# Delta-rule attention in a ViT layer: all 128 triangles inverted together on VectorE, one problem per partition, instead of pair by pair on TensorE

## The chip, the cores and the metric

The kernel runs on one core of one Trainium2 chip. The metric is the time of one execution in device microseconds (us). Two timed runs of the kernel before gave 203.38 and 203.75 us, median 203.56. PE is TensorE, DVE is VectorE, ACT is ScalarE, POOL is GpSimd, SP is the engine that issues most DMAs.

## The reference, cut to what matters

16 images give 16 sequences of 37 tokens (36 patches and a class token) of width 256. One layer follows: gated delta-rule attention with 8 heads (keys and queries 128 wide, values 64 wide), a residual and a layer norm, an int8-quantized linear layer, a residual and a layer norm.

```python
beta = sigmoid(x @ Wb) * 2.0
alpha = exp(-exp(A_log) * softplus(x @ Wa + dt_bias))
q = l2norm(silu(causal_conv4(x @ Wq)));  k = l2norm(silu(causal_conv4(x @ Wk)));  v = silu(causal_conv4(x @ Wv))
def step(state, q_t, k_t, v_t, a_t, b_t):              # for t in 0..36, per sequence and head
    retained = einsum('bhvk,bhk->bhv', state, k_t)
    state = a_t * (state - b_t * retained * k_t) + b_t * v_t * k_t
    o_t = einsum('bhvk,bhk->bhv', state, q_t)
out = out * rsqrt(mean(out * out) + 1e-5) * o_norm_w * silu(x @ Wg)
y = layernorm(x + out @ Wo);  result = layernorm(y + int8_linear(y))
```

Neither kernel runs the scan over t. For each of the 16 x 8 = 128 pairs of sequence and head the recurrence becomes a unit lower triangular system of 37 x 37: its entries are products k_t . k_s with decay and beta. The output is (inverse of the triangle) applied to the values and to the decayed products k . q.

## The kernel before, in words

Tokens are kept transposed (hT: 256 features on 2 x 128 partitions, 592 tokens free). The eight heads are four pairs v = 0..3. Per pair there are five conv chunks c (k and q of each head, and v for both). A chunk is projected on PE (`project`, L1258, two halves of 296 tokens, fp32), copied by ACT to a padded tile xp (`copy_xp`, L429), started by ACT (`tap0`, L438), given three more taps by DVE (`tap`, L698) and put through SiLU by ACT (`silu`, L454).

Eight sequence pairs (NCP) are stacked: sequence 2n sits on partitions 0 to 39, sequence 2n+1 on 64 to 103. Per head and pair, 16 small matmuls make the scores k.k and k.q together (`scores`, L1315). `scan` (L740) makes the decay factors from alpha, which `spread_alpha` (L1300, L1303) replicated on PE. `decayed` (L750) multiplies. The triangle is inverted in two levels. The 10 x 10 blocks on the diagonal are solved by back substitution on DVE (`sub_product` L817, `sub_difference` L822, nine steps) after `gather` (L1348) and `replicate` (L1332) brought their entries to PSUM. The rest takes a product with the off-diagonal part and three rounds (`z_product` L1358, `p_product` L1368, `inverse_round` L1383 with `w_round` L863 on DVE). `output` (L1394) applies it to v. ACT squares and copies the result (L478, L484), DVE reduces (`o_norm`, L871, L874), POOL takes the power -0.5 (`o_scale`, L356) and multiplies (`o_normed`, L364). `o_trans` (L1402), `gated` (L881) and the out projection (`first_out`, `third_out`, `last_out`, L1414 to L1426) end the attention.

The order on every engine is written out by hand as a list of calls: four pairs overlap, so the inverse and the output of pair v run beside the projections and convs of later pairs. Engines meet by semaphores, and each engine executes its list strictly in order. SP issues the loads of inputs and weights in the first 20 us and then only waits for the stores of the result. POOL, outside its start, has only powers and `o_normed`, until the last stage. The last stage after the attention (layer norm, quantizing, int8 linear layer, layer norm, stores; from L1156 on DVE) is the same code in both kernels.

Of the kernel before, what the change touches and what calls it, by code (L numbers as in the profile page):

```python
# [57 lines left out]
C_ID = 0  # L58
C_IDB = C_ID + P
C_ME = C_IDB + CW  # L60
C_MD = C_ME + TP
C_LOC = C_MD + TP
C_DB = C_LOC + BL
C_END = C_DB + NB * TP

ZEROED = NC + 2 + 4 + 1 + 6


def rows_of(n):

    return P if n < NT - 1 else TAIL
# [7 lines left out]
def vit_layer(nc, xT, wlin, wq, wk, wv, wg, wab, wo, pos, vecs, taps, adt, onw, consts, sels, wffn, fvec, out):  # L79
    with ExitStack() as ctx:  # L80
        def sb(name, shape, dt=F32):
            return ctx.enter_context(nc.sbuf_tensor(name, shape, dt))

        def bank2(name):
            return ctx.enter_context(nc.psum_tensor(name, [P, 2, 512], F32))
# [27 lines left out]
        ebeta = sb("ebeta", [ROWS, NCP * H])  # L113
        ebeta1 = sb("ebeta1", [ROWS, NCP * H])
        rbeta = sb("rbeta", [ROWS, NCP * H])
        beta = sb("beta", [ROWS, NCP, H])

        expA = sb("expA", [PARA + H, 1])
        negA = sb("negA", [PARA + H, 1])
        zabs, zexp, zln, zpos, zsp = [sb(n, [PARA + H, HTOK]) for n in ("zabs", "zexp", "zln", "zpos", "zsp")]  # L120
        alpha = sb("alpha", [PARA + H, CW])
        rest = [sb(f"rest{j}", [PARA + H, CW]) for j in range(2)]
        mid = sb("mid", [PARA + H, CW], BF16)
        parts = sb("parts", [ROWS, 2, CW], BF16)
# [10 lines left out]
        dec = [sb(f"dec{h}", [ROWS, CW]) for h in range(2)]
        E = [[sb(f"E{p}{h}", [ROWS, NCP, 2, TP]) for h in range(2)] for p in range(2)]
        xgd = sb("xgd", [ROWS, 2 * NCP, BL])
        xgc = sb("xgc", [ROWS, 2 * NCP, BL])
        n2r = sb("n2r", [ROWS, 2 * NCP])
        n2 = sb("n2", [ROWS, 2 * NCP])  # L140
        rk2 = sb("rk2", [ROWS, 2 * NCP])
        cs = sb("cs", [ROWS, 2 * NCP])
        kn = [sb(f"kn{p}", [ROWS, 2 * NCP]) for p in range(2)]
        eq = sb("eq", [ROWS, 2, 2, NCP])
        half_c = sb("half_c", [ROWS, 2 * NCP])
        mhalf_c = sb("mhalf_c", [P, NCP])
        spr = [sb(f"spr{h}", [ROWS, NCP, NR]) for h in range(2)]
        tri = sb("tri", [ROWS, 2, NCP, BL])
        tric = sb("tric", [ROWS, 2, NCP, BL])
        tmp = sb("tmp", [ROWS, 2, NCP, BL])  # L150
        T0 = [sb(f"T0{h}", [ROWS, NCP, TP]) for h in range(2)]
        Zm = [sb(f"Zm{h}", [ROWS, NCP, TP]) for h in range(2)]
        Pm = [sb(f"Pm{h}", [ROWS, NCP, TP]) for h in range(2)]
        R = sb("R", [ROWS, NCP, 2, VD])
        W = [sb(f"W{h}", [ROWS, NCP, TP]) for h in range(2)]
# [1539 lines left out]
```

## Time and profile before

| what | us |
|---|---|
| median of 2 runs | 203.56 |
| profiled execution, its own time | 194.89 |
| its span, first to last instruction | 193.1 |
| PE busy in the span | 168.9 |
| DVE busy | 138.0 |
| ACT busy | 76.4 |
| POOL busy | 48.4 |
| first `stats` of the last stage starts | 173.6 |

The profile gives, for one execution, the busy time of each engine, the granted TensorE clock, the chain of work that ended last, groups of instructions by line, and DMA queues. A granted clock of 1.00 is 2.4 GHz and 0.50 is 1.2 GHz.

### The profile page before, as it was taken

The page shows a single profiled execution, that of the slowest core. Times are in us where ns is not written, and L with a number is a line of the kernel's source. Part 1 is how long each engine was busy: PE and PEld are TensorE (multiplying, and loading weights), DVE is VectorE, ACT ScalarE, POOL GpSimd, SP SyncE. Part 2 cuts the span into 40 slices and gives each one's busy share as a digit, 9 for nine tenths or more (in the row PEclk, how much of TensorE's full clock was granted, in tenths as well). Part 3 has the DMA queues.
Part 4 walks back from the last instruction along what each step waited for, and adds up shares of the span by engine and source line. Part 5 has one row for each costly group of instructions (what it writes and reads, how often), then busy time and mean ns, then how long its engine had stood idle before and what let it go on. Part 6 is the DMA issues. An engine that isn't in the chain of part 4 may idle for free.

```text
span 193.1 us, 6426 instructions
## 1 busy us (share of the span) xinstructions
PE 168.9 (87%) x2688; PEld 125.1 (65%) x2688; DVE 138.0 (71%) x344; ACT 76.4 (40%) x148; POOL 48.4 (25%) x54
## 2 busy tenths in 40 slices
PE   7999994499999799999999999999979999990520
PEld 3777672267757578677789567789768888870310
DVE  0112049977999999999999759999898375038592
ACT  2000784664747383464952023480024204005702
POOL 8100000000600007000410005601860266607251
PEclk9999999559999999999999759999996999998555
DMA  5999920000000000000000000000000000000003
GB/s 132 312 324 295 379 86 0 0 0 3 2 5 0 3 0 3 3 0 3 5 3 3 3 3 0 3 5 5 3 3 3 3 3 3 2 2 0 0 0 126
DMA packets 7027, 8.37 MB, mean 43 GB/s; under 512 B 1439, under 2 KB 5487, under 8 KB 6999
## 3 DMA queue, kind: packets, MB, share of 16 engines
q1 hardware_dynamic: 6373, 7.87, 12.8%
q8 instruction: 21, 0.34, 0.8%
q10 hardware_dynamic: 626, 0.10, 0.3%
q14 instruction: 7, 0.06, 0.1%
HBM read 7.36 MB, written 0.61 MB: 41 GB/s over the span
## 4 chain that ended last, share of the span: by engine, by line
PE 63%; DVE 11%; SPq 9%; issue 8%; DMA 4%; POOL 3%; DVEq 0%; POOLq 0%; ACT 0%; ACTq 0%
PE PA L1258 18%; PE PR L1332 4%; PE PY L1383 4%; DVE conv L698 4%; PE PS L1383 4%; DMA onw_sb<-onw 4%; PE PS L1315 3%; PE PR L1324 3%; PE PA L1340 3%; PE PY L1315 3%; PE PR L1348 3%; PE PR L1416 2%; PE PY L1358 2%; POOL x_sb L399 2%; PE PY L1394 2%
## 5 line engine op out<-in xcount | busy, mean ns | idle before, releaser
L698 DVE SCALAR_TENSOR_TENSOR conv<-xp,tap_sb,conv 128x592 f32<-128x592 f32 x60 | 48.8, 826 | 0.4
L429 ACT ACTIVATE xp<-PA 128x296 f32<-128x296 f32 x40 | 16.7, 420 | 46.1 <-PE PA L1258 45.2
L350 POOL TENSOR_TENSOR kn<-n,half_c 104x16 f32<-104x16 f32 x4 | 12.5, 3135 | 74.8 <-DVE n L766 74.8
L356 POOL TENSOR_TENSOR onrm<-omean,mhalf_c 104x8 f32<-104x8 f32 x8 | 13.0, 1635 | 50.9 <-DVE omean L874 45.7
L1258 PE MATMUL PA<-hT,wq_sb 128*128 128x296 f32 x64 | 19.5, 433 | 0.9 <-ACT xp L429 0.9
L1258 PE MATMUL PA<-hT,wk_sb 128*128 128x296 f32 x64 | 19.8, 444 | 0.0
L438 ACT ACTIVATE conv<-xp,tap_sb 128x592 f32<-128x592 f32 x20 | 15.5, 782 | 0.2
L1258 PEld LDWEIGHTS PA<-hT,wq_sb 128*128 128x128 f32 x64 | 11.6, 194 | 5.5 <-issue 2.5
L1258 PEld LDWEIGHTS PA<-hT,wk_sb 128*128 128x128 f32 x64 | 12.0, 198 | 4.8 <-issue 1.7
L454 ACT ACTIVATE KQ<-conv 128x592 f32<-128x592 f32 x16 | 11.0, 706 | 1.5 <-DVE conv L698 1.3
L817 DVE TENSOR_TENSOR tmp<-PR,tri 104x144 f32<-104x144 f32 (+8 forms) x36 | 8.6, 238 | 3.8 <-PE PR L1332 2.1
L1258 PE MATMUL PA<-hT,wv_sb 128*128 128x296 f32 x32 | 11.0, 477 | 0.0
L822 DVE TENSOR_TENSOR tri<-tri,tmp 104x144 f32<-104x144 f32 (+8 forms) x36 | 9.7, 270 | 0.5
L364 POOL TENSOR_TENSOR ogn<-osb,onrm 104x512 f32<-104x512 f32 x8 | 9.3, 1174 | 1.5 <-PE PA L1402 1.3
L1266 PE MATMUL PA<-hT,wg_sb 128*128 128x296 f32 x32 | 9.3, 423 | 0.0
L464 ACT ACTIVATE gateT<-PA 128x296 f32<-128x296 f32 x8 | 3.3, 418 | 13.9 <-PE PA L1266 13.9
L863 DVE TENSOR_TENSOR W<-Pm,PY 104x320 f32<-104x320 f32 x12 | 5.7, 479 | 4.2 <-PE PY L1383 4.2
L1258 PEld LDWEIGHTS PA<-hT,wv_sb 128*128 128x128 f32 x32 | 6.4, 216 | 3.4 <-issue 2.0
L1332 PE MATMUL PR<-spr,cst 40*40 40x488 f32 x32 | 8.5, 657 | 0.0
L1239 PE MATMUL PA<-x_sb,wlin_sb 128*128 128x288 f32 x24 | 8.4, 432 | 0.0
L1239 PE MATMUL PS<-x_sb,wlin_sb 128*128 128x288 f32 x24 | 8.3, 429 | 0.0
L863 DVE TENSOR_TENSOR W<-Pm,PS 104x320 f32<-104x320 f32 x12 | 5.8, 481 | 2.7 <-PE PS L1383 2.7
(174 smaller groups left out, 328.9 us busy)
## 6 DMA issues: line engine op xcount, KB each, us to landing
x_sb<-xT SPq DMA_DIRECT2D x12, 144.0 KB, 3.3
wk_sb<-wk SPq DMA_DIRECT2D x4, 256.0 KB, 6.4
wq_sb<-wq SPq DMA_DIRECT2D x4, 256.0 KB, 6.6
wlin_sb<-wlin SPq DMA_DIRECT2D x6, 128.0 KB, 3.3
wv_sb<-wv SPq DMA_DIRECT2D x4, 128.0 KB, 6.5
wg_sb<-wg SPq DMA_DIRECT2D x4, 128.0 KB, 6.4
wo_sb<-wo SPq DMA_DIRECT2D x1, 512.0 KB, 6.6
out_rows<-res SPq DMA_DIRECT2D x1, 384.0 KB, 2.6
```

What stands on the lines that cost most here:

```text
L350: gp.tensor_tensor(kn[v % 2][:, :], n2[:, :], half_c[:, :], ALU.pow).then_inc(kn_made, 1)
L356: gp.tensor_tensor(onrm[h][:, :], omean[h][:, :], mhalf_c[0:ROWS, :], ALU.pow).then_inc(onrm_made[h], 1)
L429: act.activation(dst[:, half * HSEQ:(half + 1) * HSEQ, 0:T], PA[:, half, 0:HTOK].rearrange("p (n t) -> p n t", t=T), ACT.Copy).then_inc(xp ...
L438: act.activation(conv[c][:, :].rearrange("p (n t) -> p n t", t=T), xp[c][:, 0:NSEQ * TP].rearrange("p (n t) -> p n t", t=TP)[:, :, 0:T], A ...
L454: act.activation(dst, src, ACT.Silu).then_inc(silu_done[c], 1)
L698: dve.scalar_tensor_tensor(y_c, xp[c][:, j:j + NSEQ * TP].rearrange("p (n t) -> p n t", t=TP)[:, :, 0:T], tap_sb[:, i:i + 1], y_c, ALU.mul ...
L863: dve.tensor_tensor(W[h][:, :, :], Pm[h][:, :, :], HOME[h][0:ROWS, 0, 0:NCP * TP].rearrange("p (n t) -> p n t", t=TP), ALU.subtract).then_ ...
L1239: mm = pe.matmul((PA, PS)[m][:, half, 0:HPATCH], wlin_sb[:, j, m * P:(m + 1) * P], x_sb[:, half, j, :], start=(j == 0), stop=(j == NF - 1))
L1258: mm = pe.matmul(PA[:, half, 0:HTOK], wt[:, w, k, h * KD:(h + 1) * KD], hT[:, k, half * HTOK:(half + 1) * HTOK], start=(k == 0), stop=(k = ...
L1315: mm = pe.matmul(SC[h][s * SEAT:s * SEAT + TP, n, 0:2 * TP], KQ[h][:, 2 * n + s, 0, :], KQ[h][:, 2 * n + s, :, :].rearrange("p x t -> p (x ...
L1332: mm = pe.matmul(PR[r, h, 0:NCP * NR], cst[r, C_MD:C_MD + TP], spr[h][r, :, :].rearrange("p n r -> p (n r)"), start=True, stop=True)
L1383: mm = pe.matmul(HOME[h][r, 0, n * TP:(n + 1) * TP], Zm[h][r, n, :], moving[r, n, :], start=True, stop=True)
```

## The change

The order of the work is turned around. All eight key chunks are projected and convolved first, then queries and values (`CHUNKS`). Each head's k.k scores go from PSUM to an SBUF tile `XK` with tokens on partitions (ACT, `copy_kk`). SP stores them pair of heads by pair of heads to DRAM and loads them back as `KKp`, in which each of 128 partitions holds one 40 x 40 problem. The gates alpha and beta also reach that layout by four DMAs. One scan of 1,600 elements on DVE makes the decay of all problems (`Dp`), which is stored to DRAM too and loaded token by token as `decS` for the k.q products. DVE then forms the inverse of all 128 triangles in 36 steps, each one product and one subtraction on 128 partitions, both with all operands in SBUF. The inverse goes through DRAM back to `XK`, rows 0 to 27 ahead of rows 28 to 39. Then PE makes `m_product` and `output` of all eight heads, 16 small matmuls each.

Gone are `gather`, `replicate`, `z_product`, `p_product`, the rounds, the block substitution, the replication of alpha, and their selector constants. POOL takes over five of the 20 conv chunks entirely (chunks 4, 10, 13, 16, 19: a first tap, three scaled taps and three additions each). The k norms become one power of 37 elements on 128 partitions. The output steps of all heads (square, reduce, power, scaling, transposes, gating, out projection) come after the inverse. Weights for v and gates load in one DMA each; out weights come behind the gate layout DMAs.

```diff
+CHUNKS = ([("k", h) for h in range(H)]
+          + [c for p in range(NPAIR) for c in (("q", 2 * p), ("q", 2 * p + 1), ("v", p))])
+BY_POOL = (4, 10, 13, 16, 19)
+XROWS = 28
+XSPLIT = (0, 2 * NCP, HN)
...
+            def store_keys(p):
+                m = slice(2 * p * NCP, 2 * (p + 1) * NCP)
+                sp.wait_ge(kk_copied, 2 * p + 2)
+                sp.dma_start(kk_d[:, m, :], XK[:, m, :]).then_inc(kk_stored, 16)
+            def load_keys(p):
+                sp.wait_ge(kk_stored, 16 * (p + 1))
+                for s in range(2):
+                    sp.dma_start(problems(KKp, p, s),
+                                 kk_d[s * SEAT:s * SEAT + TP, 2 * p * NCP:2 * (p + 1) * NCP, :].rearrange("t m c -> m t c")).then_inc(kk_landed, 16)
+            def load_decay():
+                sp.wait_ge(dec_stored, 16)
+                for s in range(2):
+                    sp.dma_start(decS[s * SEAT:s * SEAT + TP, :, :],
+                                 dec_d[s * SEAT:(s + 1) * SEAT, :, :].rearrange("m t c -> t m c")).then_inc(dec_landed, 16)
+            store_keys(0)
+            load_keys(0)
+            store_decay()
+            store_keys(1)
+            load_keys(1)
+            load_decay()
+            for p in range(2, NPAIR):
+                store_keys(p)
+                load_keys(p)
+            sp.wait_ge(inv_step, 2 * XROWS - 1)
+            sp.dma_start(x_d[:, 0:XROWS, :], Xp[:, 0:XROWS, :]).then_inc(x_stored, 16)
...
+            sp.wait_ge(inv_step, 2 * T - 1)
+            sp.dma_start(x_d[:, XROWS:TP, :], Xp[:, XROWS:TP, :]).then_inc(x_stored, 16)
+            sp.wait_ge(x_stored, 16 * 2)
+            for g in range(2):
+                for s in range(2):
+                    m = slice(XSPLIT[g], XSPLIT[g + 1])
+                    sp.dma_start(XK[s * SEAT + XROWS:s * SEAT + TP, m, :],
+                                 x_d[s * SEAT:(s + 1) * SEAT, XROWS:TP, :][m].rearrange("m t c -> t m c")).then_inc(x_landed[g], 16)
...
+            def scaled_tap(i, j):            # POOL
+                gp.tensor_scalar(prod[:, :].rearrange("p (n t) -> p n t", t=T), seats(xp[b][:, j:j + NSEQ * TP])[:, :, 0:T],
+                                 tap_sb[:, i * KS + j:i * KS + j + 1], None, ALU.mult).then_inc(prod_made, 1)
+            def added_tap(i, j):             # POOL
+                gp.tensor_tensor(conv[b][:, :], conv[b][:, :], prod[:, :], ALU.add).then_inc(conv_tap[i], 1)
+            def k_norm():
+                gp.wait_ge(norm_step, 1)
+                gp.tensor_tensor(kabs[:, :], n2[:, :], half_c[:, :], ALU.pow).then_inc(kabs_made, 1)
...
+            def inverse_product(m):
+                r, c = T - 1 - m, m + 1
+                dve.wait_ge(inv_step, 2 * m + 1)
+                dve.tensor_tensor(upd[:, 0:r * c].rearrange("p (r c) -> p r c", c=c),
+                                  KKp[:, m, m + 1:T].unsqueeze(2).broadcast_to([P, r, c]),
+                                  Xp[:, m:m + 1, 0:c].broadcast_to([P, r, c]), ALU.mult).then_inc(inv_step, 1)
+            def inverse_update(m):
+                r, c = T - 1 - m, m + 1
+                dve.wait_ge(inv_step, 2 * m + 2)
+                dve.tensor_tensor(Xp[:, m + 1:T, 0:c], Xp[:, m + 1:T, 0:c],
+                                  upd[:, 0:r * c].rearrange("p (r c) -> p r c", c=c), ALU.subtract).then_inc(inv_step, 1)
...
+            def m_product(h):
+                pe.wait_ge(x_early, 32)
+                pe.wait_ge(x_landed[min(h // 2, 1)], 32)
+                pe.wait_ge(e_made, h + 1)
+                for n in range(NCP):
+                    for s in range(2):
+                        r = slice(s * SEAT, s * SEAT + TP)
+                        mm = pe.matmul(PM[h % 2][r, n * TP:(n + 1) * TP], XK[r, h * NCP + n, :], E[h][r, n, :], start=True, stop=True)
```

The written order on DVE is: the taps of chunks 0 to 3, 5 to 9 and 11 with the scan among them; then, after the wait for all keys, `key_squares`, `key_reciprocals`, `key_scales`, `decayed_keys` and `scaled_keys` (1,369 elements each) and `inverse_start` among six taps of chunks 12 and 14; then the 36 steps with nine more taps, eight `q_norm` and eight `decayed_queries` among the first sixteen; then the output steps. On POOL: chunk 4, five of the seven operations of chunk 10, `k_norm`, the two left of chunk 10, chunks 13, 16 and 19, then `o_scale` and `o_normed` of heads 0 to 7 in pairs. ACT, on which each chunk costs two copies, a first tap and a SiLU, takes its own first tap for the other 15 chunks.

## Rows read from the trace of the kernel before

**Rows 1.** The page, parts 1 and 2: busy time; granted clock in 40 slices, in tenths.
```profile
PE 168.9 (87%) x2688; PEld 125.1 (65%) x2688; DVE 138.0 (71%) x344; ACT 76.4 (40%) x148; POOL 48.4 (25%) x54
...
PEclk9999999559999999999999759999996999998555
```

**Rows 2.** The page, part 4: the chain that ended last, by engine.
```profile
PE 63%; DVE 11%; SPq 9%; issue 8%; DMA 4%; POOL 3%; DVEq 0%; POOLq 0%; ACT 0%; ACTq 0%
```

**Rows 3.** The chain in order of time: start us, us, what, matmul records.
```profile
26.72 0.75 DVE wo_sb L889
...
68.86 1.19 PE PA L1258 x4
...
85.56 0.74 PE PS L1383 x32
...
92.86 1.02 PE PS L1394 x32
...
113.86 1.22 PE PY L1383 x32
...
170.96 0.43 PE PR L1426 x2
...
173.59 0.43 DVE st L1156
```

**Rows 4.** Groups by line and shape: busy us, mean ns | idle before.
```profile
L698 DVE SCALAR_TENSOR_TENSOR conv<-xp,tap_sb,conv 128x592 f32<-128x592 f32 x60 | 48.8, 826 | 0.4
L429 ACT ACTIVATE xp<-PA 128x296 f32<-128x296 f32 x40 | 16.7, 420 | 46.1 <-PE PA L1258 45.2 <-DVE conv L698 0.9
L438 ACT ACTIVATE conv<-xp,tap_sb 128x592 f32<-128x592 f32 x20 | 15.5, 782 | 0.2
L356 POOL TENSOR_TENSOR onrm<-omean,mhalf_c 104x8 f32<-104x8 f32 x8 | 13.0, 1635 | 50.9 <-DVE omean L874 45.7 <-PE PA L1402 5.2
...
L454 ACT ACTIVATE KQ<-conv 128x592 f32<-128x592 f32 x16 | 11.0, 706 | 1.5 <-DVE conv L698 1.3
...
L329 POOL MEMSET xp<- 128x643 f32 x5 | 2.9, 633 | 0.3 <-POOLq L1689 0.3
...
L494 ACT ACT_TABLE_LOAD x1 | 1.3, 1283 | 0.0
```

**Rows 5.** All engines in order of time: ACT's first copy of a projection, and what released it.
```profile
18.48 0.42 ACT L429 ACTIVATE xp<-PA 128x296 f32<-128x296 f32 x1 [12.12 <-PE PA L1258]
```

**Rows 6.** DVE's instructions in order of time: start us, us, operation, shapes.
```profile
49.58 2.32 DVE L698 SCALAR_TENSOR_TENSOR conv<-xp,tap_sb,conv 128x592 f32<-128x592 f32 x3
...
142.40 0.24 DVE L817 TENSOR_TENSOR tmp<-PR,tri 104x80 f32<-104x80 f32 x1
142.68 1.05 DVE L822 TENSOR_TENSOR tri<-tri,tmp 104x80 f32<-104x80 f32 x1
...
145.97 0.19 DVE L817 TENSOR_TENSOR tmp<-PR,tri 104x32 f32<-104x32 f32 x1
146.19 0.19 DVE L822 TENSOR_TENSOR tri<-tri,tmp 104x32 f32<-104x32 f32 x1
```

**Rows 7.** POOL's instructions in order of time.
```profile
49.85 3.33 POOL L350 TENSOR_TENSOR kn<-n,half_c 104x16 f32<-104x16 f32 x1 [44.32 <-DVE n L766]
...
142.58 2.04 POOL L364 TENSOR_TENSOR ogn<-osb,onrm 104x512 f32<-104x512 f32 x2 [1.34 <-PE PA L1402]
```

**Rows 8.** DMA: packets, MB, share of 16 engines' span; an issue's us to landing.
```profile
q1 hardware_dynamic: 6373, 7.87, 12.8%
...
q10 hardware_dynamic: 626, 0.10, 0.3%
...
out_rows<-res SPq DMA_DIRECT2D x1, 384.0 KB, 2.6
```

**Rows 9.** Busy time of engines in two windows, then granted clock (PEclk).
```profile
34.00:36.00 2.00, 0.00 (x0) 0.00 (x0) 1.97 (x4) 0.34 (x1) 0.00 (x0) 0.50 0.00 0
44.00:45.00 1.00, 1.00 (x6) 0.51 (x6) 1.00 (x2) 0.00 (x0) 0.00 (x0) 0.93 0.07 16
```

More of the change, by code:

```diff
@@ L135, in vit_layer @@
[L135 to L144, printed above, removed]
@@ new lines, in _ @@
+            tap(6, 1)
+            tap(5, 3)
+            tap(7, 1)
+            tap(6, 2)
+            tap(7, 2)
+            tap(6, 3)
+            tap(7, 3)
+            make_beta()
+            tap(8, 1)
+            out_weights()
+            tap(8, 2)
+            ffn_weights()
+            tap(8, 3)
+            tap(9, 1)
+            tap(9, 2)
+            tap(9, 3)
+            tap(11, 1)
+            tap(11, 2)
+            tap(11, 3)
+            key_squares()
+            tap(12, 1)
@@ new lines, in _ @@
+            key_reciprocals()
+            tap(12, 2)
+            key_scales()
+            decayed_keys()
+            tap(12, 3)
+            scaled_keys()
+            tap(14, 1)
+            tap(14, 2)
+            inverse_start()
+            tap(14, 3)
+            inverse_product(0)
+            q_norm(0)
+            inverse_update(0)
+            decayed_queries(0)
+            inverse_product(1)
+            decayed_queries(1)
+            inverse_update(1)
+            q_norm(1)
+            inverse_product(2)
@@ new lines, in ab, with project @@
+            def ab(half):
+                pe.wait_ge(h_step, 7 + 2 * half)
+                take(4 + half, zab_made, half + 1)
+                for k in range(DC):
+                    mm = pe.matmul(PAB[half][0:2 * H, 0:HTOK], wab_sb[:, k, :], hT[:, k, half * HTOK:(half + 1) * HTOK],
+                                   start=(k == 0), stop=(k == DC - 1))
+                mm.then_inc(ab_done, 1)
+            def project(i, half):
+                wt, landed, at = weights_of(i)
+                pe.wait_ge(landed, 16)
+                j = (2 * i + half) % 4
+                take(j, xp_copied, 2 * i + half + 1)
+                for k in range(DC):
+                    mm = pe.matmul(B[j][:, 0:HTOK], wt[:, k, at:at + P], hT[:, k, half * HTOK:(half + 1) * HTOK],
+                                   start=(k == 0), stop=(k == DC - 1))
+                mm.then_inc(proj_done, 1)
@@ new lines, in residual @@
+            def residual(n):
+                t = slice(n * P, n * P + rows_of(n))
+                if n == 0:
+                    pe.wait_ge(wo_ready, 1)
+                    pe.wait_ge(eq_made, H)
+                if n < NT - 1:
+                    pe.wait_ge(e_made, H)
+                else:
+                    pe.wait_ge(m_copied, H)
+                for c in range(DC):
+                    pe.matmul(PX[n][:, c * P:(c + 1) * P], hT[:, c, t], ident[:, :], start=(c == 0 and n % 2 == 0), stop=False)
@@ new lines, in _ @@
+            read[2] = (h_step, 7)
+            read[1] = (h_step, 9)
+            read[3] = (h_step, 9)
+            ab(0)
+            project(0, 0)
+            ab(1)
+            project(0, 1)
+            project(1, 0)
+            project(1, 1)
+            project(2, 0)
+            project(2, 1)
+            project(3, 0)
+            project(3, 1)
+            project(4, 0)
+            project(4, 1)
+            project(5, 0)
+            project(5, 1)
+            key_scores(0)
+            key_scores(1)
```

1903 lines of the change are left out of this document (802 added, 1101 removed).

## The prediction, on record before the changed kernel ran

> **What bounds the kernel now.** I read the page's busy lines first [rows 1]: PE is busy 168.9 of 193.1 us and DVE 138.0, so both are nearly full and neither alone explains the end. The chain of waits decides: 63% of it is PE and 11% DVE [rows 2], so PE's written order sets the end up to 173.6 us, where the first layer norm starts [rows 3]. The last stage takes 193.1 - 173.6 = 19.5 us and is not touched. The start is the second loss: DVE makes no tap before 27.5 us, because it waits for the out weights until 26.7 [rows 3].
>
> **The measure.** All sums are in the profiled execution's span, 193.1 us (its own time is 194.89). The runs' median is 203.56, so I multiply a span by 203.56 / 193.1 = 1.054.
>
> **What the change removes.** On PE the rounds, block products, gathers and replications go. PE keeps 20 chunks of two projections at 1.19 us [rows 3], 48 us, and is no longer the bound. This gain is worth only what the new chain leaves, so I walk that chain.
>
> **1. Keys.** ACT's first copy ends at 18.9 us now [rows 5]; two short gate projections go ahead of the first, so it stays near there. A chunk costs PE 2.4 us; ACT 0.84 + 0.78 + 0.71 = 2.3 us; DVE three taps at 0.77 us from start to start (2.32 for three) [rows 3, 4, 6]. The out-weights wait is gone, so taps start near 22. By the last key score ACT has 10 chunks' copies (8.4), nine first taps (7.0), eight SiLUs (5.7), the gate chain (one table load 1.3 [rows 4], an exponential of 1,332 elements 1.6 at the SiLU's rate, four short ones: about 4.5), two gate copies (0.8) and eight score copies of 0.43: 29.8 us from 18.4, so 48.2. Two waits come on top: 1.5 us while the first chunks arrive, and chunk 4. Its copies end near 34.5 and POOL's seven operations follow. Two-input ones lie between the 1.02 us of a 104x512 one (2.04 for two [rows 7]) and 592/512 of that, 1.18; I take 1.12. A POOL operation with one tensor and a scalar isn't in the trace; it lies between a memset of 643 columns, 0.63 [rows 4], and 1.12; I take 0.75, nearer to the memset since it too has one stream less. That is 4 x 0.75 + 3 x 1.12 = 6.4 us, plus DVE's taps in between (point 4), about 10.7 in all. ACT, in order, waits for it with key 5's SiLU and everything behind. The fourth score copy ends near 48 and the eighth near 54.
>
> **2. Through DRAM.** A store or load takes 2.6 us to land [rows 8]. Small runs of 160 bytes: q10 moved 626 packets averaging 160 bytes in 0.3% of 16 x 193.1 us, 15 ns each; q1's 6,373 packets of 1.2 KB cost 62 ns each [rows 8]. I take 15, the row of like size, and keep 62 as the upper end. SP works in order: key store 1 at 48.1, landed 50.7; its two loads and the two decay loads are issued by 52.5. The decay load is 5,120 runs, 320 per engine, 4.8 us, and key store 2 queues behind it: landed 59.5. Then load 2 and store 3 (0.9 + 2.6) to 63.0, load 3 (0.9 + 2.6) to 66.5. DVE is through its taps at about 63 and waits for this. So the block is not hidden, and each nanosecond per run counts.
> By the Trainium skill (DMA: Bandwidth & Descriptors, § Why a DMA increments its semaphore by 16 and not by 1) a transfer runs on the largest number of engines up to 16 that divides its slowest dimension, here 40, so on 10. No row shows it; at 15 ns the decay load would be 7.7 us and the sum below 2.9 us longer.
>
> **3. Scaling.** From 66.5: the squares 0.2, five taps 3.9, reciprocals and scales 0.6, two products of 1,369 elements at 1.5 = 7.7. Beside it `k_norm`: 16 columns took 3.33 us [rows 7], so 37 take 7.7. `inverse_start` and one tap: inversion starts at 75.4. POOL's chunks stand still behind `k_norm` from about 63 on.
>
> **4. The inverse.** Step m has (36 - m)(m + 1) elements, twice; over 36 steps 16,872. An 80-element operation takes 0.24 and a 32-element one 0.19, and the dependent next starts 0.03 to 0.04 later [rows 6]: 0.157 + 0.035 + 1.04 ns per element. 72 x 0.192 + 16,872 x 1.04 ns = 31.4 us. Nine taps (7.0), eight k.q products (3.3) and eight small scalings (0.9) stand among them: 42.6 us.
> Then the collision. At 142.68 the subtraction with both inputs in SBUF took 1.05 us where the product of the same size, with one input in PSUM, took 0.24; POOL's two-input operation ran from 142.58 [rows 6, 7]. So such a DVE operation waits for POOL's whole operation, less its own start-up of about 0.2. The power at 49.85 did not hold three taps up (2.32 for three). Every inverse step and every tap has two SBUF inputs, and 23 POOL operations (2 of chunk 10 and 21 of chunks 13, 16, 19) fall into this stretch: 13 x 0.75 + 10 x 1.12 = 21.0, less 23 x 0.2, less 2 for those that meet k.q products from PSUM: 14.4 us. Ends: 0, if one-input POOL operations and taps don't collide; 21.0 + 13 x 0.37 = 25.8, if each costs 1.12 in full. The inverse ends at 75.4 + 42.6 + 14.4 = 132.4.
> By the Trainium skill (SBUF — State Buffer, § SBUF: two separate sides) the pair of ports is an exclusive lock between a GpSimd operation and a DVE one with two SBUF inputs; the row agrees (1.05 against 0.24).
>
> **5. The inverse back to PE.** Rows 0 to 27 are stored 7.1 us ahead of the end (the last nine steps: 2,760 x 1.04 ns + 18 x 0.24). Store 3.8 (2.0 + 573 KB at q1's 319 GB/s [rows 8]), 3,584 runs 3.4, load about 2.6: over at +2.7. The late store queues behind its runs and lands at +3.9, its first loads at +6.6. PE starts at 139.0.
>
> **6. The tail, now for all eight heads.** PE has stood idle and its clock has fallen: with PE idle the granted clock was 0.50 at 34 to 36 us, and 0.93 at 44 to 45 with PE busy [rows 9]; a group of 32 records then takes 1.22 instead of 0.74 [rows 3]. To the first power: 1.22 x 2 + 1.7 + square 0.6 + reduce 0.7 + 0.6 = 6.0. Then POOL: per head a power 1.64 [rows 4] and 1.02 to scale, 0.1 between: 22.0 for eight. PE's own tail (8 x 0.74 + 8 x 1.02 + 8 x 0.51 + 21 x 0.43, about 27) fits beside it if the clock returns after some 9 us. After the last scaling: transposes 1.0, gating 0.8, five out products 2.1: 3.9. So 139.0 + 31.9 = 170.9, plus 19.5 = 190.4. The chain of before spends 8%, 15 us, in gaps that nothing explains [rows 2]; my spacings hold most, I add 4. **Span 194.4, time 205.**
>
> **The rivals.** (A) **POOL and DVE run side by side.** Then point 4 loses 14.4 and point 1 about 4: span 176, 185.5 us. For it: the power in [rows 7] cost the taps nothing. Against it: the 1.05 us row [rows 6].
> (B) **Small runs are slow**, slower than before. Place: SP's in-order chain, in which key store 2 stands behind the decay load. Price: at 62 ns, +15 there, +10.5 on the early inverse rows, +2.5 on keys and late rows: span 222, 234 us; at half way 219. Since DVE already waits at 15 ns, it decides from the first nanosecond, and 2% slower is reached at about 20 ns. For: no row has a destination scattered over token rows. Against: q10's rows are as short and cost 15.
> (C) **The clock stays low in the tail**, slower. PE's last 15 us of tail work at 1.65 times is +10, the last out products +2: span 206, 217.5. For: the last three slices stand at 0.5 with PE's work thin [rows 1]. Against: in the tail PE is busy 9 us out of 10.
> (D) It doesn't do what it says, e.g. POOL's operations cost the upper end: +9 and +2 more in point 1, span 206, 217.
>
> **How the numbers follow.** Forecast 0.45 (own range 196 to 214; of it 0.12 faster, 0.23 same, 0.10 slower), A 0.20, B 0.13, C 0.12, D 0.10 (of it 0.03 same). About 2% (199.5 to 207.6) is what can be told from no change. Faster 0.32, same 0.26, slower 0.42. Range 188 to 224: below, most of a partly missing collision; above, B at half way, C and D.
>
> **What would show it.** The last key load lands near 66 and DVE stands before it. In the stretch 76 to 132, inverse operations beside POOL's adds of 592 last about 1 us more than their neighbours. DVE's 72 steps add up to 31 us outside that. PE idles with a clock of 0.50 before about 139. POOL is gapless for 22 us in the tail. I am wrong if the key stage ends far from 54 on ACT, if steps beside POOL show 0.3 to 0.5 us, or if PE and not POOL is the tail's chain.

## The result and the profile after

| | kernel before | changed kernel |
|---|---|---|
| median of the runs, us | 197.86 (10 runs) | 200.98 (11 runs) |
| range, us | 195.01 to 203.75 | 199.71 to 201.94 |
| profiled span, us | 193.1 | 198.6 |

The ratio is 1.026, 95% interval 1.022 to 1.031: the changed kernel is slower. It compares the fast runs of both kernels, and leaves out five slower ones of the kernel before, above 198 us. I had forecast 205 us, slower as the likeliest sign (0.42), from a span of 194.4. The span came out at 198.6, 4.2 us longer. The time came out 4 us shorter all the same, because I had multiplied by 1.054, from two runs of the kernel before that lay above most of its later ones. The two errors cancel by luck, so the steps below count for more than the total.

The page of the changed kernel, parts 1, 2 and 4: busy time, granted clock in 40 slices, the chain by engine.

```profile
PE 143.1 (72%) x1680; PEld 112.5 (57%) x1680; DVE 124.9 (63%) x233; ACT 79.2 (40%) x159; POOL 107.8 (54%) x87
...
PEclk9999999996699985558856969579555558999555
...
PE 28%; POOL 23%; DVE 17%; DMA 13%; issue 8%; ACT 5%; SPq 3%; POOLq 1%; DVEq 0%; ACTq 0%
```

PE lost 26 us of work and DVE 13, and the kernel still got longer: no engine is even 75% busy. In [rows 1, 2] one engine, PE, was the chain. Now the chain goes from engine to engine. Three places of it decide, and the experiments take them one by one.

**Place 1, the keys through DRAM.** SP's queue in order of time (start us, us to issue):

```profile
48.92 0.32 SPq L310 DMA_DIRECT2D kk_d<-XK  x1
51.60 0.99 SPq L315 DMA_DIRECT2D KKp<-kk_d  x2
52.71 4.18 SPq L326 DMA_DIRECT2D decS<-dec_d  x2
56.93 4.04 SPq L310 DMA_DIRECT2D kk_d<-XK  x1
64.25 0.86 SPq L315 DMA_DIRECT2D KKp<-kk_d  x2
65.15 0.47 SPq L310 DMA_DIRECT2D kk_d<-XK  x1
68.60 0.85 SPq L315 DMA_DIRECT2D KKp<-kk_d  x2
```

The two decay loads hold SP for 4.18 us. The key store behind them, 0.32 us long when the queue is free, takes 4.04 us to issue. DVE then waits for the last load, and POOL for DVE (DVE and POOL in order of time):

```profile
72.90 0.19 DVE L852 TENSOR_SCALAR n<-KKp 128x37 f32<-128x37 f32 x1 [8.27 <-DMA KKp<-kk_d]
...
73.17 6.84 POOL L414 TENSOR_TENSOR kabs<-n,half_c 128x37 f32<-128x37 f32 x1 [5.29 <-DVE n L852]
```

**Place 2, the inverse beside POOL's conv chunks.** Rows of all engines in order of time, from 95 us on; those of PE and ACT are left out:

```profile
95.35 0.82 DVE L847 SCALAR_TENSOR_TENSOR conv<-xp,tap_sb,conv 128x592 f32<-128x592 f32 x1
95.68 1.78 POOL L410 TENSOR_TENSOR conv<-conv,prod 128x592 f32<-128x592 f32 x1 [0.17 <-POOL prod L401]
96.10 1.64 DVE L882 TENSOR_TENSOR upd<-KKp,Xp 128x252 f32<-128x252 f32 x1
97.44 1.93 POOL L393 TENSOR_SCALAR conv<-xp,tap_sb 128x592 f32<-128x592 f32 x1
...
97.66 1.33 DVE L847 SCALAR_TENSOR_TENSOR conv<-xp,tap_sb,conv 128x592 f32<-128x592 f32 x1
...
98.91 0.41 DVE L889 TENSOR_TENSOR Xp<-Xp,upd 128x252 f32<-128x252 f32 x1
```

The step of 252 elements takes 1.64 us beside POOL's two-input addition, and ends 0.28 us after it; the other one of that size takes 0.41. The tap beside POOL's one-input operation takes 1.33, not 0.82. Over the 36 steps there are ten holds beside additions (nine of 1.11 to 1.24 us, one of 0.85) and eleven beside one-input operations (nine of 0.41 to 0.50, two of 0.16). They make 15.8 us, 11.6 of it in the steps and 4.2 in the taps among them. (The expectations below say 16.2, which takes in a tap ahead of the first step, and count 11 and 11.)

**Place 3, the tail.** Windows: stretch, its length, busy us of PE, weight loads, DVE, ACT and POOL (with instructions), then the granted clock, the share of DMA and GB/s:

```profile
138.00:144.00 6.00, 0.34 (x11) 0.37 (x13) 0.32 (x2) 0.00 (x0) 0.00 (x0) 0.53 0.72 112
144.00:150.00 6.00, 6.00 (x150) 6.00 (x148) 0.85 (x2) 2.49 (x6) 0.64 (x1) 0.50 0.11 10
150.00:156.00 6.00, 6.00 (x149) 6.00 (x147) 2.10 (x4) 2.44 (x6) 5.38 (x5) 0.50 0.01 3
156.00:164.00 8.00, 8.00 (x140) 7.34 (x136) 2.36 (x6) 3.65 (x8) 4.94 (x5) 0.50 0.01 3
164.00:170.00 6.00, 6.00 (x84) 4.66 (x82) 1.98 (x5) 2.31 (x5) 4.69 (x4) 0.86 0.01 3
```

PE stands from 136.1 to 143.7, and then works without a pause for more than 20 us at 0.50, which is 1.2 GHz. POOL, which I took for the pace of this stage, waits inside it:

```profile
149.36 1.67 POOL L420 TENSOR_TENSOR onrm<-omean,mhalf_c 104x8 f32<-104x8 f32 x1 [23.28 <-DVE omean L914]
...
161.63 2.04 POOL L427 TENSOR_TENSOR ogn<-osb,onrm 104x512 f32<-104x512 f32 x2 [2.32 <-PE B L1313]
```

### The profile page after: what moved, and what is told of

The parts are those of the page before. It is cut to its first block, busy times and chain, and to the rows that moved or that the text cites. A ratio compares the mean times of both kernels' runs of the same rounds, so it can differ in the third digit from the quotient of the medians.

```text
span 198.6 us, 4197 instructions
## 1 busy us (share of the span) xinstructions
PE 143.1 (72%) x1680; PEld 112.5 (57%) x1680; DVE 124.9 (63%) x233; ACT 79.2 (40%) x159; POOL 107.8 (54%) x87
## 4 chain that ended last, share of the span: by engine, by line
PE 28%; POOL 23%; DVE 17%; DMA 13%; issue 8%; ACT 5%; SPq 3%; POOLq 1%; DVEq 0%; ACTq 0%
DVE upd L882 8%; POOL prod L401 7%; DMA kk_d<-XK 7%; PE B L1304 6%; PE B L1207 6%; POOL conv L410 6%; DVE Xp L889 5%; PE B L1294 4%; PE B L1240 4%; POOL kabs L414 3%; PE B L1331 3%; DMA XK<-x_d 3%; POOL conv L393 2%; SPq L326 2%; DMA KKp<-kk_d 2%
## 5 line engine op out<-in xcount | busy, mean ns | idle before, releaser
L401 POOL TENSOR_SCALAR prod<-xp,tap_sb 128x592 f32<-128x592 f32 x15 | 29.8, 1987 | 0.9
L410 POOL TENSOR_TENSOR conv<-conv,prod 128x592 f32<-128x592 f32 x15 | 24.1, 1610 | 2.5 <-POOL prod L401 1.7
L882 DVE TENSOR_TENSOR upd<-KKp,Xp 128x36 f32<-128x36 f32 (+17 forms) x36 | 23.5, 652 | 0.8
L550 ACT ACTIVATE xp<-B 128x296 f32<-128x296 f32 x40 | 15.8, 417 | 13.4 <-PE B L1240 8.3
L1240 PE MATMUL B<-hT,wq_sb 128*128 128x296 f32 x64 | 20.7, 476 | 0.0
L1269 PE MATMUL B<-Qt,Kt 128*40 128x40 f32 x256 | 7.9, 231 | 16.8 <-DVE x_sb L895 10.4
L889 DVE TENSOR_TENSOR Xp<-Xp,upd 128x36 f32<-128x36 f32 (+17 forms) x36 | 16.9, 470 | 0.8
L1240 PE MATMUL B<-hT,wk_sb 128*128 128x296 f32 x64 | 16.7, 417 | 0.0
L1240 PEld LDWEIGHTS B<-hT,wq_sb 128*128 128x128 f32 x64 | 13.6, 221 | 4.5 <-issue 1.7
L1304 PE MATMUL B<-R,wlin_sb 40*40 40x64 f32 x256 | 13.6, 288 | 0.0
L1304 PEld LDWEIGHTS B<-R,wlin_sb 40*40 40x40 f32 x256 | 12.4, 167 | 0.7 <-issue 0.6
```

Of the source, the lines that this page charges most:

```text
L401: gp.tensor_scalar(prod[:, :].rearrange("p (n t) -> p n t", t=T), seats(xp[b][:, j:j + NSEQ * TP])[:, :, 0:T], tap_sb[:, i * KS + j:i * KS ...
L410: gp.tensor_tensor(conv[b][:, :], conv[b][:, :], prod[:, :], ALU.add).then_inc(conv_tap[i], 1)
L550: act.activation(dst[:, half * HSEQ:(half + 1) * HSEQ, 0:T], B[(2 * i + half) % 4][:, 0:HTOK].rearrange("p (n t) -> p n t", t=T), ACT.Copy ...
L882: dve.tensor_tensor(upd[:, 0:r * c].rearrange("p (r c) -> p r c", c=c), KKp[:, m, m + 1:T].unsqueeze(2).broadcast_to([P, r, c]), Xp[:, m:m ...
L889: dve.tensor_tensor(Xp[:, m + 1:T, 0:c], Xp[:, m + 1:T, 0:c], upd[:, 0:r * c].rearrange("p (r c) -> p r c", c=c), ALU.subtract).then_inc(i ...
L1240: mm = pe.matmul(B[j][:, 0:HTOK], wt[:, k, at:at + P], hT[:, k, half * HTOK:(half + 1) * HTOK], start=(k == 0), stop=(k == DC - 1))
```

## The experiments

All but one edit the changed kernel (median 200.98 us). The theory: keys through DRAM, then the inverse held up by POOL, then a tail at half clock, one behind the other. The rivals stand in each expectation. Ratios are to the kernel before.

### Small matmuls against the cold clock

```diff
             gates(1, 3)
+            pe.wait_ge(gate_silu, 8)
+            for i in range(34):
+                pe.matmul(B[2][:, :], warm[:, 0:P], warm[:, :], start=True, stop=True)
             m_product(0)
```

> 34 matmuls of 128x512 that nothing reads are put on TensorE before the first product against the inverses, where TensorE otherwise waits for the last steps and for the way back. In the changed kernel the granted clock is 0.50 from 138 us to about 165, through all the delta matrices, and the tail on GpSimd starts with a matmul result. Theory (the tail is slow because TensorE enters it at 1.2 GHz after its waits): the clock is 1.00 from the first product on, GpSimd's waits for the output matmuls (2.32 and 1.31 us) and half of the 5.7 us from the first product to the first power go, and the time falls by 4 to 7 us. Rival (GpSimd's own work is the bound of the tail, 27 us with only 3.6 us of waits for TensorE): the clock rises and the time falls by under 3 us. Second rival: the matmuls run past the landing of the inverses and push the first product back, slower by 2 to 4 us.

Measured: 193.84 us, 7.1 less (ratio 0.991, 0.987 to 0.995). PE in order of time and two windows of this kernel:

```profile
137.15 7.29 PE L1421 MATMUL B<-warm 128*128 128x512 bf16 x33 [0.74 <-ACT gateT L589]
144.77 1.42 PE L1294 MATMUL B<-x_sb,XK 40*40 40x40 f32 x64 [0.34 <-issue]
...
150.00:156.00 6.00, 5.26 (x196) 5.05 (x190) 2.81 (x6) 4.08 (x8) 6.00 (x6) 1.00 0.02 5
156.00:164.00 8.00, 8.00 (x153) 6.58 (x151) 4.83 (x10) 3.13 (x6) 8.00 (x7) 1.00 0.01 3
```

The product starts 1.1 us later than without the matmuls, and yet POOL's stretch from first power to last scaling falls from 27.0 to 20.9 us, gapless (6.00 and 8.00 busy). The clock was worth 6.2 us there and 1.6 between product and first power. The first rival falls; the second is right that the product comes later, but by less than the clock gives back.

### The decay loads last on SP

```diff
-            load_decay()
             for p in range(2, NPAIR):
                 store_keys(p)
                 load_keys(p)
+            load_decay()
```

> The two loads of the decay blocks (5,120 short runs in all) are issued on SP's queue behind all the key stores and key loads, not between the first and the second pair of heads. Theory (key stores 2 to 4 waited for SP, which stood 4.18 and 4.04 us at the issue behind the decay loads, and their data queued behind the decay data): the last key load lands at 63 to 67 us and not at 72.9, the decay blocks land before the scaling needs them, VectorE's inverse starts 4 to 8 us earlier and the time falls by 4 to 8 us. Rival A (it only trades places: the scaling needs the decay blocks as much as the keys): the last of either lands at about 72 us as before, time within 1 us. Rival B (the inverse starts earlier but then meets more of GpSimd's late chunks and the wait for the last one, and ends when it did): the inverse starts 5 us earlier and lasts 4 to 5 us longer, the time falls by under 2 us.

Measured: 195.11 us, 5.9 less (ratio 0.998, 0.995 to 1.001). DVE and POOL of this kernel, in order of time:

```profile
64.40 0.19 DVE L852 TENSOR_SCALAR n<-KKp 128x37 f32<-128x37 f32 x1
...
66.31 1.68 POOL L410 TENSOR_TENSOR conv<-conv,prod 128x592 f32<-128x592 f32 x1 [0.17 <-POOL prod L401]
67.95 7.77 POOL L414 TENSOR_TENSOR kabs<-n,half_c 128x37 f32<-128x37 f32 x1
...
75.82 0.71 DVE L876 TENSOR_TENSOR Xp<-cs,kabs 128x37 f32<-128x37 f32 x1 [2.41 <-POOL kabs L414]
```

The keys are there at 64.4, 8.5 us earlier, and DVE doesn't wait. But the inverse starts only 4.2 us earlier (77.2). The power, ready to go at 64.6, stood behind chunk 10's operations on POOL until 67.95, and DVE waits for it. Half of the gain went into a queue that the late landing had kept clear. Rival A was ill founded: the scaling doesn't read the decay blocks at all; their first reader, the k.q product, stood at 81.8. Rival B falls too: the inverse lasts 56.6 us, no longer than in the changed kernel.

### POOL's additions small, then its scaled taps too

```diff
-                gp.tensor_tensor(conv[b][:, :], conv[b][:, :], prod[:, :], ALU.add)
+                gp.tensor_tensor(conv[b][:, 0:T], conv[b][:, 0:T], prod[:, 0:T], ALU.add)
```

> GpSimd's additions of products to its convolution sums take in 37 of 592 columns; the rest of each addition is left out. Its 20 scaling operations per tap and 592 columns stay as they are. Theory (GpSimd's two-input operation of 1.6 us holds a VectorE operation for as long as they overlap, its one-input operation only about 0.45 us of its 1.9): of the 16.2 us that VectorE's inverse steps lose, 11 holds of about 1.15 us go and 11 of about 0.45 stay; the inverse falls from 56.9 to about 45 us, chunk 4 ends 4 us earlier, and the time falls by 12 to 16 us. Rival (every GpSimd operation holds alike, by its time): the additions are 9 of 21 late operations, the inverse falls by 6 to 7 us and the holds beside the scalings stay at over 1 us each.

Measured: 185.22 us, 15.8 less (ratio 0.949, 0.944 to 0.953). The inverse takes 45.4 us. What is left of the holds, in this kernel's timeline:

```profile
105.37 1.96 POOL L401 TENSOR_SCALAR prod<-xp,tap_sb 128x592 f32<-128x592 f32 x1
...
105.74 0.95 DVE L889 TENSOR_TENSOR Xp<-Xp,upd 128x342 f32<-128x342 f32 x1
106.72 0.52 DVE L882 TENSOR_TENSOR upd<-KKp,Xp 128x342 f32<-128x342 f32 x1
```

A one-input POOL operation of 1.96 us costs one DVE step 0.43 and leaves the next, which it also overlaps, alone. The theory holds; the rival that every POOL operation holds by its time falls.

> As the run before, and GpSimd's scaled taps take in 37 of 592 columns as well; only its first tap of each chunk is whole. The rest of the scalings and additions is left out. Theory: the inverse falls to 42 to 43 us (its 31.4 + 11.2 of own work and little else), the fourth and the eighth key scores no longer wait for chunk 4 (7.7 us of ScalarE's wait before them), so the key loads land 3 to 5 us earlier, limited by the decay loads; time lower by 17 to 22 us. Rival (the holds by one-input operations are small, but the start of the inverse is set by the queue and not by chunk 4): the same inverse, the start unmoved at 81 us, time lower by 14 to 15 us.

Measured: 181.84 us, 19.1 less (ratio 0.931, 0.928 to 0.934). The inverse starts at 75.5 (5.9 earlier) and lasts 43.9, a little over the 42 to 43 expected. The second key store was issued at 42.1 and not at 48.9, so chunk 4 no longer holds ACT up. SP's queue of this kernel:

```profile
42.06 0.32 SPq L310 DMA_DIRECT2D kk_d<-XK  x1
```

The rival (start unmoved) falls.

### No chunk on POOL at all

```diff
-BY_POOL = (4, 10, 13, 16, 19)
+BY_POOL = ()
```

with `tap0` of those chunks in ACT's list and their 15 taps in DVE's; the output is complete.

> GpSimd does no convolution chunk: the five that it had (4, 10, 13, 16, 19) get their first tap on ScalarE and the other three on VectorE, as the fifteen others have. VectorE gets 15 taps of 0.75 us more (11.3 us, of which 6 taps or 4.5 us lie among the inverse's steps and 3 more ahead of them), and loses GpSimd's holds (16.2 us in the inverse alone). Theory (the holds cost VectorE more than the work that GpSimd takes from it): the inverse falls from 56.9 to 46 to 49 us, chunk 4 comes 3 to 5 us earlier, and the time falls by 8 to 13 us. Rival (VectorE's own added work before the scaling delays the inverse's start as much as it gains later): start of the inverse at 81 us or after, time within 3 us.

Measured: 184.19 us, 16.8 less (ratio 0.942, 0.937 to 0.947), more than I expected. Groups of DVE's taps, first of the changed kernel, then of this one (busy us, mean ns | idle before):

```profile
L847 DVE SCALAR_TENSOR_TENSOR conv<-xp,tap_sb,conv 128x592 f32<-128x592 f32 x45 | 47.4, 1078 | 13.5 <-ACT conv L559 13.3
```

```profile
L817 DVE SCALAR_TENSOR_TENSOR conv<-xp,tap_sb,conv 128x592 f32<-128x592 f32 x60 | 48.2, 830 | 6.0 <-ACT conv L524 5.6
```

DVE does 60 taps in the time in which it did 45. POOL took 15 taps off it and gave the same time back as holds in the taps alone (11.3 us in all 45); the 11.6 us of holds in the inverse's steps came on top. The inverse starts at 76.8, so the rival falls, and lasts 44.9 us with six taps more in it. A tap between two dependent steps also covers the latency between them: from the start of a step of 186 elements to the start of what follows are 0.27 us when that is a tap, and 0.39 when it is the next step.

### The decay loads in rows 0 to 31 and 32 to 39

```diff
-                    sp.dma_start(decS[s * SEAT:s * SEAT + TP, :, :],
-                                 dec_d[s * SEAT:(s + 1) * SEAT, :, :].rearrange("m t c -> t m c"))
+                    for t in (slice(0, 32), slice(32, TP)):
+                        sp.dma_start(decS[s * SEAT + t.start:s * SEAT + t.stop, :, :],
+                                     dec_d[s * SEAT:(s + 1) * SEAT, t, :].rearrange("m t c -> t m c"))
```

> Each of the two decay loads is issued as two, token rows 0 to 31 and 32 to 39; the same 5,120 runs of 160 bytes. In the changed kernel they moved at about 104 GB/s while the key loads moved at about 170. Theory (a load over 40 partitions is dealt to 10 of the 16 engines, one over 32 to 16; the runs themselves cost 15 ns each on an engine): the decay loads take 6 to 7 us and not 9.9, the last key load lands at 69 to 70 us and not at 72.9, time lower by 2 to 4 us. Rival (the cost is by the run or by the issue, whatever the rows): the landing stays at 72.9 us or comes later by the two more issues, time within 1 us.

Measured: 200.89 us, no difference (ratio 1.020, 1.015 to 1.026). DMA in two windows (last two columns: share of the 16 engines' time, GB/s), first of the changed kernel, then of this one:

```profile
54.00:56.00 2.00, 2.00 (x67) 1.81 (x64) 0.18 (x2) 1.74 (x4) 0.00 (x0) 1.00 0.97 101
...
57.00:58.00 1.00, 1.00 (x5) 0.76 (x4) 0.96 (x2) 0.97 (x2) 0.00 (x0) 1.00 0.94 102
```

```profile
54.00:56.00 2.00, 2.00 (x47) 1.72 (x42) 0.66 (x2) 1.45 (x3) 0.00 (x0) 1.00 1.36 161
...
57.00:58.00 1.00, 1.00 (x5) 0.76 (x5) 0.92 (x2) 0.97 (x3) 0.00 (x0) 1.00 1.60 107
```

From 57 to 58 us the share goes from 0.94 to 1.60 (packets overlap, so it can pass 1) and the rate stays. An estimate from these two rows: a run of 160 bytes held an engine for 24 ns, and now for 38. At the start the rate did rise, to 161 GB/s, and over 54 to 62 us it is 123 and not 105. By the Trainium skill (DMA: Bandwidth & Descriptors, § Why a DMA increments its semaphore by 16 and not by 1) the 40 rows go to 10 engines; the trace does not tell the engines apart, but the grown share fits. It bought no time: the next key load was issued at 64.35 us, against 64.25 before, though the share was only 0.44 and 0.23 in the windows from 62 and 63 us. The theory's second half, a run of 15 ns and 6 to 7 us for the decay loads, falls. What makes a run longer here than in the key loads (15 ns, an estimate from a share of 0.76 at 126 GB/s from 65 to 66 us in the changed kernel), and what then holds the key store behind, stays open. SP's issue of the loads grew to 5.63 us, that of the store behind them fell from 4.04 to 1.34.

### The inverse with one column

```diff
-                r, c = T - 1 - m, m + 1
+                r, c = T - 1 - m, 1
```

> Each of the inverse's 72 operations takes in one column and not m+1; the other columns are left out. Theory (the time of a step is its elements, 1 ns each beyond 0.16 us; VectorE's inverse sets the end): the 31.4 us of own work fall to 13 to 14, and the inverse's end moves from 138 to 122 to 126 us; below 126 it does not pay, since GpSimd's last chunk, which TensorE needs as well, ends at 126. Time lower by 12 to 15 us. Rival (the operations' fixed part or the waits between them carry the length): the inverse falls by under 8 us. Rival 2 (the holds shift onto other operations and are taken twice in the now denser order): the inverse's end is not before 130 us.

Measured: 184.33 us, 16.7 less (ratio 0.940, 0.936 to 0.945). An undisturbed step now takes 0.16 to 0.23 us, so the elements' price is right, but the stretch falls only from 56.9 to 46.4 us. The holds stay, about 15 us, and DVE now waits 7.7 us for PE and ACT, 6 more than before (3.5 us for a conv and 2.9 for a k.q product are the longest). The end, 127.3, lies 3.2 us behind POOL's last addition (124.1), past the 122 to 126 expected. It is short of the 130 of rival 2, and no hold is taken twice. The first product starts 9.0 us earlier. The rest of the gain is the clock: PE's gate products and transposes ran up to the first product, the clock was 0.96 from 130 to 136 us and 1.00 after, and POOL's stretch took 21.5 us.

### The kernel before with the early DVE start alone

```diff
-            out_weights()
             tap(0, 1, 0)
...
             block_scales(0)
+            out_weights()
```

> The kernel before, with the one transposing copy of the out weights on VectorE moved from the head of VectorE's list to behind the first block scales. In the kernel before, VectorE's first taps stand at 49.6 us, in the changed one at 22.6. Theory (a part of what the change does, VectorE's early start, is no part of its way of inverting and is worth something by itself): the first taps start at about 23 us, and the time falls by 3 to 6 us below the kernel before. Rival (TensorE and GpSimd set the pace there, and the taps have slack): within 1 us.

(The expectation misquotes the row: the first taps of the kernel before stood at 27.4 us.) Measured: 187.81 us, ratio 0.959, 0.956 to 0.962, 8 us less than the kernel before and more than the 3 to 6 expected. Windows of the kernel before, then of this one:

```profile
30.00:36.00 6.00, 1.38 (x5) 0.68 (x4) 5.89 (x9) 2.04 (x3) 0.00 (x0) 0.83 0.00 0
36.00:42.00 6.00, 5.54 (x22) 3.10 (x24) 5.76 (x12) 4.24 (x9) 0.00 (x0) 0.50 0.00 0
```

```profile
30.00:36.00 6.00, 4.93 (x46) 3.07 (x44) 5.76 (x12) 5.96 (x12) 0.00 (x0) 1.00 0.00 0
36.00:42.00 6.00, 6.00 (x78) 4.47 (x77) 5.86 (x13) 3.64 (x7) 0.71 (x1) 1.00 0.02 4
```

First taps at 19.8 us; PE is busy 4.93 us and not 1.38 in the first window, and keeps its clock. So the change had an advantage that has nothing to do with how it inverts. Against this kernel the changed one is 7% slower, not 3%.

### The repairs together

> Three repairs together, with the row split of the decay loads left in: no convolution chunk on GpSimd, the decay loads behind all key stores and key loads on SP's queue, and the 34 matmuls ahead of the first product. Alone they gave 16.8, 5.9 and 7.1 us. Theory (they act at three places one behind the other, and the GpSimd queue that took back half of what the earlier key landing gave is now empty): the last key load lands at 59 to 61 us, the inverse starts at 68 to 69 us and not at 76.8, lasts 45 us, the clock is 1.00 from the first product on; the time is 167 to 170 us. Rival (the gains overlap: VectorE, which has no cover of taps left at 60 us, becomes the bound in front of the scaling, and the queries' chunks after it): the inverse lasts 48 us or more, the time is 172 to 176 us.

Measured: 177.21 us (ratio 0.892, 0.880 to 0.905). The front came out as expected: keys at 60.6, inverse from 68.7 to 113.7, 45.0 long, so the rival of overlapping gains falls. The tail did not. PE, then two windows:

```profile
109.33 7.29 PE L1407 MATMUL B<-warm 128*128 128x512 bf16 x33 [0.73 <-ACT gateT L555]
119.12 1.42 PE L1280 MATMUL B<-x_sb,XK 40*40 40x40 f32 x64 [2.51 <-issue]
...
118.00:124.00 6.00, 4.88 (x146) 4.88 (x148) 0.85 (x2) 2.29 (x5) 0.44 (x1) 0.75 0.31 43
124.00:130.00 6.00, 6.00 (x150) 6.00 (x148) 2.10 (x4) 2.65 (x6) 5.35 (x5) 0.50 0.01 3
```

PE stood 2.5 us between the added matmuls and the product, the clock fell to 0.50, and POOL's stretch was 27.8 us again.

> As the run before, and the scaling of the outputs by their norms (128x512 in 104 rows, eight times 1.0 us on GpSimd) goes to VectorE, which is busy under half of that stretch; GpSimd keeps the eight powers of 1.6 us. Theory (with the clock at 1.00 the tail is paced by GpSimd's 8 x 2.6 us = 21 us): the stretch from the first power to the last scaling falls to 15 to 17 us, the time by 3 to 6 us more. Rival (TensorE's products and the second copies of the outputs pace it at the full clock too, or VectorE's added 0.6 us sit in its queue ahead of the sums): within 1 us of the run before.

Measured: 168.49, 168.80, 175.46 and 176.27 us: two groups, so no ratio. The profiled one, 168.80, kept the clock at 1.00 behind a gap of 2.0 us. The mean granted clock was 0.88 and 0.90 in the two short runs and 0.84 in the two long ones. Two things had changed at once, and the gap alone seemed able to go either way. Two last runs part them, with 44 matmuls instead of 34.

> As the run of four edits, with 44 matmuls ahead of the first product and not 34. There the matmuls ended at 116.6 us, TensorE stood 2.5 us until the product at 119.1, and the clock went from 1.00 to 0.50 at 121.5 us, for 20 us. Theory (the gap undid what the matmuls were for): without a gap the clock stays 1.00 to the end of the gates, as in the run with the matmuls alone, where the gap was 0.3 us; the stretch from the first power on GpSimd to the last scaling falls from 27.8 to 21 to 22 us, the time from 176 to 169 to 171 us. Rival (the clock falls with the small products themselves, gap or not): 176 us as before.

Measured: 169.00 us (168.22 to 169.07; ratio 0.864, 0.861 to 0.868).

```profile
109.83 9.44 PE L1407 MATMUL B<-warm 128*128 128x512 bf16 x43 [0.73 <-ACT gateT L555]
119.51 1.42 PE L1280 MATMUL B<-x_sb,XK 40*40 40x40 f32 x64 [0.24 <-issue]
...
118.00:124.00 6.00, 5.76 (x198) 4.86 (x196) 0.85 (x2) 2.90 (x7) 0.42 (x1) 1.00 0.34 45
124.00:130.00 6.00, 5.29 (x202) 4.97 (x197) 3.45 (x6) 4.33 (x11) 6.00 (x5) 1.00 0.02 5
```

The gap is 0.24 us, the clock stays, POOL's stretch is 20.9 us. The theory holds; the rival that the small products themselves lower the clock falls.

> As the last run, and the scaling of the outputs on VectorE. In the run of it with 34 matmuls the clock happened to stay 1.00 in one look behind a gap of 2.0 us, and its times lay at 168.5 and 176. Theory (two effects: the clock worth 6 to 7 us, the moved scaling worth 2 to 4 us at the full clock): all runs at 166 to 169 us, 2 to 4 us under the run before. Rival (the moved scaling is worth all of it and the clock little): 168 us here, and the run before at 173 us or more.

Measured: 168.33 us (ratio 0.861, 0.858 to 0.863), 0.7 us under the last, and the two intervals overlap. Three runs stood at 168.07 to 168.44 and one at 171.12, above the 166 to 169 expected of all. The clock's part of the theory holds (no run at 175), but the 2 to 4 us for the moved scaling were not there, and the rival falls too, since the run before stood at 169. With POOL emptied, its powers wait for DVE's means (1.70 and 1.57 us).

From the changed kernel to the one of 169.00 us the spans differ by 198.6 - 167.2 = 31.4 us: start of the inverse 12.5, its length 11.8, product to first power 1.6, POOL's stretch 6.2, less 0.7 that other parts took more. That kernel beats both: 14% under the kernel before, 10% under the kernel before with its out weights moved. Inverting this way pays once POOL is silent beside it: that repair alone gave 184.19 us, under the 187.81 of the kernel before with its out weights moved. The other two repairs together, with POOL's chunks left in, were not run.

## Why the prediction was right or wrong

| step | predicted, us | measured | 
|---|---|---|
| 1 key store 1 (of 0 to 3) issued | 48.1 | 48.9 |
| 2 last key load landed | 66.5 | 72.9 |
| 3 scaling | 8.9 | 8.5 |
| 4 inverse, of it own work / holds | 57.0: 42.6 / 14.4 | 56.9: 39.4 / 15.8, and a wait of 1.7 |
| 5 end of inverse to first product | 6.6 | 5.3 |
| 6 first product to first power | 6.0 | 5.7 |
| 6 POOL's stretch | 22.0 | 27.0 |
| 6 last scaling to first layer norm | 3.9 | 2.4 |
| last stage | 19.5 | 19.8 |
| gaps that nothing explains | 4 | none at these places |

**Step 1** was right in its sum, by luck in part, and wrong in POOL's price. One-input operations took 1.99 us, not 0.75, additions 1.61, not 1.12. A memset was the wrong neighbour. Rows:

```profile
33.31 2.46 POOL L393 TENSOR_SCALAR conv<-xp,tap_sb 128x592 f32<-128x592 f32 x1 [25.33 <-ACT xp L550]
35.74 2.00 POOL L401 TENSOR_SCALAR prod<-xp,tap_sb 128x592 f32<-128x592 f32 x1
37.90 1.52 POOL L410 TENSOR_TENSOR conv<-conv,prod 128x592 f32<-128x592 f32 x1
...
45.77 1.48 POOL L410 TENSOR_TENSOR conv<-conv,prod 128x592 f32<-128x592 f32 x1 [0.17 <-POOL prod L401]
...
47.28 1.30 ACT L575 ACTIVATE Kt<-conv 128x592 f32<-128x592 f32 x2 [7.68 <-POOL conv L410]
```

Chunk 4 took 13.9 us instead of 10.7, but started 1.2 us earlier, and ACT had less other work between its wait and the store than I had counted. The eighth score copy ended at 56.1 and not at 54.

**Step 2** failed: the term is the decay load, mis-sized by 5 us. It was through 9.9 us after SP began to issue it, where I had 4.8, since a run of 160 bytes held an engine for 24 ns and not 15. The last key load was there 6.4 us late: 0.8 from step 1, 3.9 because the decay load kept key store 2 behind it back (the next load went at 64.3 and not at 59.5), and 1.6 because each later pair took 4.3 and not 3.5 us. I had also left out that the issue itself occupies SP (4.18 and 4.04 us). That did not set the time: with the rows split SP was through with both 1.0 us earlier, and the next load went no earlier. The rival B had the place right and priced the run at 62 ns, too high. By the Trainium skill (DMA: Bandwidth & Descriptors, § Why a DMA increments its semaphore by 16 and not by 1) I had worked out an estimate of 7.7 us from 10 engines; it came nearer, but the row split, which should have lifted that limit, bought no time. I also missed the cheap way out, since nothing needs the decay blocks before 81.8.

**Step 4** was right in its total, by terms that cancel. The hold of a two-input operation is as [rows 6, 7] said, ten of them, 11.4 us for a forecast of 9.2 (less the 2 for k.q products). The one-input ones cost 0.50 at most, not their length. As I had also priced their length too low (0.75 less 0.2 is 0.55), 13 of them were forecast at 7.2 us and cost 4.4. The own work was 3.2 too high, for the most part because I charged the latency between dependent steps even where a tap or another operation lay between them. In the rivals, (D)'s +9 does not follow from this step's own upper end, 25.8 - 14.4 = 11.4; nothing hangs on it. Rival A (side by side) is refuted; its price, though, is confirmed: the run with the small additions and taps took 19.1 us off, and A had said 19.5.

**Step 6** failed by 5.0 us, which is rival C in part. I wrote that the clock would return after some 9 us of work; it came back only after 22. The 9 came from the kernel before, where PE worked again from about 36 us on, the window of 36 to 42 shows 22 matmuls at 0.50, eight of them with 296 or 320 columns, and [rows 9] has 0.93 at 44. The tail's products are small (150 matmuls in 6 us), and PE was as busy with them without getting the clock back. In all seven kernels whose tail ran at 0.50 the clock rose 2.0 to 4.9 us behind the start of the first out products of 128x256, and not in the 16 to 20 us of small products and transposes before them (in the changed kernel the out products start at 163.3 and the clock rises at 165.6). What brought it back was not tried by itself. C's +12 was too much for it.

Of the signs that I had named, DVE stood before the last key load, the additions held steps by about 1 us, and PE idled at 0.50. But POOL was not gapless in the tail, and the steps beside one-input operations showed the 0.41 to 0.50 us that I had called a sign of being wrong.

**The factor** from span to time, 1.054, failed: 200.98 / 198.6 is 1.012. With it the forecast span of 194.4 would have been 196.7 us, less than 1% above the 195.8 (200.98 / 1.026) that the ratio compares with. That the likeliest sign came true is luck in part.

## What to carry to other kernels

Before work is handed to GpSimd beside VectorE, price what it takes back: here 15 taps moved off VectorE cost it as much as doing them, and 12 us more in the inverse's steps. When a serial stage leaves TensorE idle, look at the clock of the stage after it, and fill the wait up to the last microsecond, for a gap of 2.5 us undid it. In an in-order DMA queue, put bulk that is needed late behind small transfers that are needed now, and then check which other queue the earlier data runs into.

## What the hardware showed that I had not expected

- A one-input fp32 operation of 592 columns on GpSimd takes longer (1.77 us undisturbed) than a two-input one (1.43), yet held VectorE for 0.41 to 0.50 us only; a two-input one held it for 1.11 to 1.24 us, nearly as long as they overlap. A power, 6.84 us long, held up no tap beside it (0.83). By the Trainium skill (SBUF — State Buffer, § SBUF: two separate sides) the pair of ports is locked for the whole operation; for the additions the trace agrees, for the one-input operations and the power it does not.
- The tail took 26.8 to 28.1 us on POOL in every profile in which PE stood 2.5 to 12 us before the first product (seven kernels), and 20.9 to 21.5 in the three with a gap of at most 0.34 us. A gap of 2.0 us did not lower the clock in the profiled execution.
- 5,120 runs of 160 bytes moved at 105 GB/s from 54 to 62 us, and at 123 with the rows split in 32 and 8, which gained no time. They took SP 3.8 to 4.3 us to issue as two loads, 5.6 and 6.0 as four.
- The power on POOL grows with its columns: 1.64 us for 8, 6.84 for 37, and 7.77 beside VectorE's taps and products.
